# Linear attention between two normalisations: where the stores of chunks 28 and 29 stand in ScalarE's closing program

### What is the reference?

```python
def _linear_attention(x, Wq, Wk, Wv, Wo, bo):
    ...
    phi_q = jax.nn.elu(q) + 1.0
    phi_k = jax.nn.elu(k) + 1.0
    ...
    def step(carry, inp):
        S, z = carry
        pq_t, pk_t, v_t = inp
        S = S + pk_t[..., :, None] * v_t[..., None, :]
        z = z + pk_t
        num = jnp.einsum('bhd,bhde->bhe', pq_t, S)
        den = jnp.sum(pq_t * z, axis=-1, keepdims=True) + EPS
        return ((S, z), num / den)
    ...
    return out @ Wo.T + bo
...
            # end of the feed-forward block
            y = t + outs
            mu = jnp.mean(y, axis=-1, keepdims=True)
            var = jnp.var(y, axis=-1, keepdims=True)
            yn = (y - mu) * jax.lax.rsqrt(var + 1e-05) * ln_g + ln_b
...
x = x + 0.5 * _L0_ffn_ref(_layernorm(x, axis=-1), ...)
x = x + _L0_attn_ref(_layernorm(x, axis=-1), ...)
x = x + 0.5 * _L0_ffn_ref(_layernorm(x, axis=-1), ...)
```

### What does the change do?

The two calls of `store_y` stand later in ScalarE's closing program. That of chunk 28 moves from behind `fourth.v_half(0)` to behind the last high half of the split scores of chunk 30, b = 0. That of chunk 29 moves from behind `third.sums(1)` to behind the last high half of chunk 31, b = 1. Nothing else changes, neither the other engines' programs nor the loop.

```diff
@@ -938,7 +938,6 @@
                 fourth.attn_half(0)
                 fourth.q_half(1)
                 fourth.v_half(0)
-                fourth.store_y()
                 fourth.sums(1)
                 fourth.k_half(1)
                 fourth.attn_half(1)
@@ -955,6 +954,7 @@
                 third.split_a(0, 2)
                 fourth.s_half(1)
                 third.split_a(0, 3)
+                fourth.store_y()
                 third.exp_relu_k(0)
                 third.back_scale(0)
                 third.back_scale(1)
@@ -976,7 +976,6 @@
                 second.split_a(0, 0)
                 second.split_a(0, 1)
                 third.sums(1)
-                third.store_y()
                 third.v_half(0)
                 second.split_a(0, 2)
                 second.split_a(0, 3)
@@ -989,6 +988,7 @@
                 second.split_a(1, 1)
                 second.split_a(1, 2)
                 second.split_a(1, 3)
+                third.store_y()
                 second.attn_half(0)
                 second.sums(1)
                 second.attn_half(1)
```

### Where does the old version spend its time?

The page is one execution under the profiler, slowest core; times in us unless marked ns, Lnnn a source line. Parts: engine busy times, 40 slices in busy tenths (PEclk is TensorE's granted clock), DMA queues, the critical chain, the costliest instruction groups (busy, mean ns, idle before and its releaser), DMA issues.

```text
span 928.0 us, 29932 instructions
## 1 busy us (share of the span) xinstructions
PE 895.7 (97%) x10252; PEld 525.3 (57%) x10252; DVE 832.5 (90%) x1537; ACT 753.6 (81%) x1301; POOL 705.9 (76%) x869
## 2 busy tenths in 40 slices
PE   3999999999999999999999999999999999999985
PEld 2555555655555655555565555565555566555562
DVE  6989889999999999999999999999999999999686
ACT  5888878888888888888888888888888888888672
POOL 3268777789777778877778977777887777887572
PEclk9999999999999999999999999999999999999998
DMA  7576798776677766768767667776667876766882
GB/s 249 137 147 134 144 182 159 143 145 150 146 167 158 157 139 151 150 149 179 156 137 149 147 147 169 158 156 138 152 147 153 175 157 137 149 129 124 155 138 68
DMA packets 421564, 139.80 MB, mean 151 GB/s; under 512 B 402576, under 2 KB 402832, under 8 KB 421520
## 3 DMA queue, kind: packets, MB, share of 16 engines
q1 hardware_dynamic: 404496, 106.73, 61.1%
q10 hardware_dynamic: 17024, 32.51, 10.5%
HBM read 21.76 MB, written 16.78 MB: 42 GB/s over the span
## 4 chain that ended last, share of the span: by engine, by line
PE 86%; DVE 4%; DMA 4%; issue 3%; ACT 1%; POOL 1%; SPq 0%; DVEq 0%; ACTq 0%; POOLq 0%
PE PJ L1596 48%; PE PJ L1701 17%; PE AV L1675 7%; PE SC L1648 6%; PE AV L1687 5%; PE AV L1672 2%; DMA AT<-ATTN 2%; DMA X<-in_L_attn_x_dram 1%; DMA shift<-in_L_ffn_ln_b_dram 1%; DVE AM L1166 1%; DMA KS<-KN 1%; DVE TP L1290 0%; ACT A L783 0%; POOL X1BO L433 0%; DVE X L1126 0%
## 5 line engine op out<-in xcount | busy, mean ns | idle before, releaser
L1596 PE MATMUL PJ<-wT,XT 128*128 128x512 f16 x2304 | 525.2, 380 | 0.2
L1596 PEld LDWEIGHTS PJ<-wT,XT 128*128 128x128 f16 x2304 | 217.5, 98 | 244.4 <-issue 3.6
L500 POOL TENSOR_TENSOR A<-AM,A 128x512 f16<-128x512 f32 x252 | 288.2, 1163 | 31.3 <-ACT A L783 31.2
L1701 PE MATMUL PJ<-wT,AT 128*128 128x512 f16 x768 | 177.2, 380 | 1.0 <-DMA AT<-ATTN 0.9
L490 POOL TENSOR_SCALAR_AFFINE_SELECT AM<-AM 128x512 f32<-128x512 f32 x124 | 79.2, 638 | 114.3 <-ACT AM L770 114.3
L783 ACT ACTIVATE A<-AM 128x512 f16<-128x512 f32 x256 | 153.7, 632 | 13.7 <-POOL AM L490 10.1
L1675 PE MATMUL AV<-VN,A 128*128 128x33 f16 x3072 | 116.5, 178 | 0.0
L1701 PEld LDWEIGHTS PJ<-wT,AT 128*128 128x128 f16 x768 | 71.5, 98 | 79.5 <-DMA AT<-ATTN 2.5
L1672 PE MATMUL AV<-SS,QS 128*128 128x33 f16 x1024 | 111.8, 178 | 0.0
L1675 PEld LDWEIGHTS AV<-VN,A 128*128 128x128 f16 x3072 | 108.9, 96 | 3.8
L1166 DVE TENSOR_TENSOR AM<-SC,causal 128x512 f32<-128x512 f32 x132 | 90.0, 684 | 20.9 <-PE SC L1648 20.3
(11 more groups left out here) (113 smaller groups left out, 1521.0 us busy)
## 6 DMA issues: line engine op xcount, KB each, us to landing
out_dram<-Y ACTq DMA_DIRECT2D x31, 512.0 KB, 3.2
X<-in_L_attn_x_dram ACTq DMA_DIRECT2D x30, 512.0 KB, 3.4
X<-in_L_attn_x_dram SPq DMA_DIRECT2D x2, 512.0 KB, 8.0
A<-in_L_attn_Wk_dram SPq DMA_DIRECT2D x1, 1024.0 KB, 9.2
A<-in_L_attn_Wq_dram SPq DMA_DIRECT2D x1, 1024.0 KB, 11.5
QS<-in_L_attn_Wv_dram SPq DMA_DIRECT2D x1, 1024.0 KB, 15.6
XT<-XH SPq DMA_TRANSPOSE x64, 3.3
QS<-in_L_attn_Wo_dram SPq DMA_DIRECT2D x1, 1024.0 KB, 5.4
```

The source lines that it names most:

```text
L500: g.tensor_tensor(A[:, b, LO, hg], AM[:, k % 4], A[:, b, HI, hg], ALU.subtract).then_inc(a_lo.sem, 1)
L1596: ins = t_.matmul(PJ[b], XT[:, w, c, b * C:(b + 1) * C], wT[m_][:, m, c, :], start=(c, w, m) == todo[0], stop=(c, w, m) == todo[-1])
L1701: ins = t_.matmul(PJ[b], AT[:, b, w, c * C:(c + 1) * C], wT[3][:, m, c, :], start=(c, w, m) == todo[0], stop=(c, w, m) == todo[-1])
```

### What were the times without the change?

| what | value |
|---|---|
| time, median of 3 (lowest to highest) | 929.17 us (927.19 to 929.96) |
| span of the profiled execution | 928.0 us |
| PE / DVE / ACT / POOL busy, share of the span | 97% / 90% / 81% / 76% |
| share of the chain that ended last: PE, DVE, DMA | 86%, 4%, 4% |
| stores of Y from 855 us on, issue to landing, min / median / max | 2.0 / 2.4 / 5.6 us |
| granted TensorE clock, 862:864, 864:866, 866:868, 868:870 us | 1.00, 0.78, 0.50, 0.86 |
| granted TensorE clock, 900:902, 902:904, 904:906, 906:908 us | 1.00, 0.67, 0.50, 0.98 |
| mean share of DMA engines, 876:878, 878:880, 880:882, 906:910 us | 1.02, 0.87, 0.00, 0.00 |
| ScalarE idle ahead of the k activations of `third` (879.06 us), for PE | 3.01 us |
| ScalarE idle ahead of `second.attn_half(0)` (906.41 us), for DVE | 0.82 us |
| VectorE writes Y of chunk 29, b = 0, at; of chunk 30, b = 0 and 1, from | 884.23 us; 917.16 us |
| twelve matmuls of a projection at full clock (895.54 us) | 2.59 us |
| scores of chunk 31 begin at, b = 1; scores of chunk 30, b = 1 | 901.17 us; 884.04 us |
| KS transposes of chunk 30 (b = 1) and the next: issued from | 875.24 us |

### Did it help?

The kernel needs nearly the same time, 0.26% less.

The kernel after takes 926.62 us, the one before 928.67 us (medians of 20 runs each); the ratio is 0.9974, with a 95% interval of 0.9964 to 0.9984. By the ratio that is 2.4 us less (1.5 to 3.3); the two medians lie 2.05 us apart, within that interval. In the two profiled executions the span goes from 928.0 to 926.7 us. The execution after was already 1.39 us behind ahead of the first hole (the attention there ends at 865.15 us against 863.76; the QS transpose that the hole waits for was issued at 860.33 against 858.95, before either place of a moved store). So from there on it gained 1.39 + 1.3 = 2.7 us.

What follows compares the result with a forecast made beforehand. TensorE was taken to bound the closing program, with two holes waiting for QS transposes. The terms 1.8 + 0.7 + 1.2 - 0.5 = 3.2 us, all on TensorE's path, gave 926.0 us, 8 in 10 between 922.8 and 929.0.

Steps and rivals of the forecast that it cites:

- The wait: At the two larger TensorE holes, 1.40 us at 863.76 and 2.23 us at 898.94, the scores wait for a QS transpose.
- The term for chunk 29: Second hole: its store, issued at 895.29 almost wholly inside the QS transpose's flight, moves out; 1.8 us gained.
- undisturbed store: Support for the gain from a flight: such a store lands in 2.0 us, about what one can take from it.
- the distance from 6.8 to 4.7: Second hole: range of QS transpose flights in us, taken as support for the 1.8 us of chunk 29's store.
- The term for chunk 28: First hole: its store, issued at 862.25, 3.3 us after its transpose, most of which has moved; 0.7 us gained.
- The term for the clock: Behind both holes: a shorter hole may give back part of both dips of the granted clock, 1.2 us in all.
- The cost of the new place of chunk 28's store: The moved store meets the KS transposes issued from 875.24, needed for the scores at 884.04; minus 0.5 us.
- the way to slower that it feared: KS transpose lands over 3 us late, new hole with clock dip, old holes stay: 932.3 us; slower given 0.05.
- a gain over 0.3%: Whole kernel: faster by over 0.3% was given 0.52, within 0.3% 0.43, slower 0.05.
- ScalarE's program: No ScalarE time saved, since both store issues are covered by running activations.

### Why was the prediction right on the time, and where its sum was not?

"Flight" is the time from the issue of a transfer to its landing; a hole is time in which TensorE waits; a dip is a stretch at a granted clock of 0.50 (1.2 GHz). The "first hole" stands ahead of the scores at 865.16 us in the profile before, the "second" ahead of those at 901.17 us. QS and KS transposes are DMA transposes on SyncE's queue.

**Main cause.** The time fell by 2.4 us (1.5 to 3.3) because the 512 KB store of chunk 29 no longer runs while the last QS transpose of the kernel is in flight. With that store alone moved behind the transpose's landing the kernel took 0.9964 of the time before (0.9951 to 0.9977); the transpose landed 5.3 us after its issue instead of 6.8, and TensorE's hole ahead of the scores of chunk 31, b = 1, was 0.67 us instead of 2.23. With the store of chunk 28 alone moved the ratio was 1.0001 (0.9985 to 1.0016).

**The wait was named rightly.** The prediction held that the scores wait for a QS transpose. In each trace the issue plus the flight gives the start of the scores within 0.15 us: 894.30 + 6.8 = 901.1 (901.17) before, 895.66 + 5.2 = 900.9 (900.98) after, 894.78 + 6.9 = 901.7 (901.79) with the store issued only 1.2 us later relative to the transpose. The profile names no releaser for this wait ("issue"), so it had to be found by this sum. For the first hole the prediction used a flight of 6.2 us, the median of four transposes; that is the flight of another one (issued at 872.18 us), and the right one took 6.1 (858.95 + 6.1 = 865.05, scores at 865.16). The two are so close that the wait was still found.

**The term for chunk 29: 1.8 us predicted, 1.56 measured** (2.23 - 0.67). The size came out near, but neither of its two supports holds. The "undisturbed store" of 2.0 us is one of the small last stores, of 128 KB. The whole store of 512 KB issued at 918.67 us takes 2.8 us by its row in the profile before (`out_dram`, 918.5 to 918.8 us):

```profile
DMA to landing us min/median/max: 2.8/2.8/2.8
```

And the distance from 6.8 to 4.7 (2.1 us) compares the transpose with one issued at 888.54 us; without the store this one takes 5.2 us, not 4.7. That the two led to 1.8 is in part luck.

**The term for chunk 28 missed: 0.7 us predicted, 0.04 measured** (hole 1.40 to 1.36, flight 6.1 both times, and with this store alone moved the hole was 1.41). The prediction took the overlap of two flights, store issued 3.3 us into a transpose of 6.1, for a delay. Moving the same store 1.15 us closer to the transpose's issue (2.15 us behind it) made the hole only 0.2 us longer. The 6.1 us are there without any store, and a transpose issued 2.3 us earlier in the same queue stands ahead of it. The store did delay a transfer, but one that TensorE was not waiting for: the AT transpose issued next on SyncE's queue (862.30 us before) takes 4.7 to 5.1 us in the six profiles with the store near its old place and 3.4 and 3.5 us in the two with it moved away. What else sets the 6.1 us is open. The traces fit this reading: a store delays the last transpose of a backlog when it is issued before the transpose ahead of that one has landed. Store issued 2.6, 1.5 or, in the run with the store earliest, 7.3 us before that landing: the last flight is 6.8 to 6.9 us. Issued within 0.1 us of it or 1.2 us after it: 0.2 us or nothing. The store issued earliest also made the transpose ahead 1.7 us longer (7.9 for 6.2). That is a pattern of five placements at two places; the backlog itself was not varied, so it is shown as a pattern and not as a mechanism.

**The term for the clock: 1.2 us predicted, for both holes; 1.1 measured, at the second alone.** From the start of the scores behind the second hole to the end of the span it is 928.0 - 901.17 = 26.83 us before and 926.7 - 900.98 = 25.72 after. All of it arises in the first 13 us: from the first POOL piece of the last normalisation on (914.02 and 912.70 us) both have 14.0 us left. That difference is the dip to 0.50 that is gone. But a dip is not a fixed price of a hole. Behind the first hole, which the change leaves alone, the clock fell before and after (3.83 and 3.85 us for twelve matmuls) and did not in the profiles of the kernels with only chunk 29's store moved, with an eighth of it, and with it issued earlier (2.59 us each); one such hole was 1.38 us long, no shorter than the 1.36 of a profile that dipped. Behind the second hole the clock fell after holes of 2.23 to 2.36 us, and once, after 2.39 us, did not. The clock also differs where no edit reaches: from 22 to 24 us into the span it was 0.51 in the profile before and 1.00 in the one after. The Trainium skill, in "TensorE: Matmul & The Clock Gate", section "What's actually happening", calls the number of matmuls at the low clock at a kernel's start run-variable. These profiles show such a variation in the middle of a kernel as well: 3.83 us in one execution and 2.59 in another for the same twelve.

So of the measured 2.4 us (1.5 to 3.3) the 1.56 us of the hole are shown by profiles that repeat it: 2.23 to 2.39 us in the five with the whole store near its old place, 0.67 in both with it moved away. The 1.1 us of the clock are what this pair of profiles has, and how often a run gains them is open. The mean granted clock of all runs does not settle it: with the store of chunk 29 alone moved it is 0.9963 against 0.9946 for the kernel before, worth an estimated 0.0017 x 926 = 1.6 us, but with that store issued only a little later or earlier, which gained no time, it is 0.9951 and 0.9955 against 0.9943.

**The cost of the new place of chunk 28's store: 0.5 us predicted, none measured.** The KS transpose that it meets did get longer, 4.7 to 6.6 us (5.8 with this store alone moved; 4.4 to 5.7 in the other kernels that leave the store away from it). It lands at 876.38 + 6.6 = 883.0 us, 2.4 us before the scores of chunk 30, b = 1, begin at 885.41. The prediction charged a delay to a transfer that had the slack for it; the trace before had the landing (875.24 + 4.7 = 879.9) and the need (884.04 us), 4.1 us apart. For the same reason the way to slower that it feared, this transpose landing too late, did not come.

**Sum.** Predicted 1.8 + 0.7 + 1.2 - 0.5 = 3.2 us; the profiles give 1.6 + 0.0 + 1.1 - 0.0 = 2.7 us from the first hole on, the ratio 2.4. The total was near by luck: one gain that did not come (0.7) was set against one cost that did not come either (0.5). The forecast of 926.0 us also started from 929.17 us, the median of three runs; that of 20 is 928.67, from which the same 3.2 us would have given 925.5 against the 926.62 measured. And a gain over 0.3%, which the prediction held for slightly likelier than not, is not what the ratio shows (0.26%), though the interval, 0.16 to 0.36%, does not exclude it. ScalarE's program was rightly given nothing: both issues lay under running activations before.

**What the size of the store does.** With 64 of the 512 KB written at the old place (16 of the 128 rows, the others left out) the flight was 6.1 us, between 5.3 (no store) and 6.8 (all of it). An eighth of the bytes kept about half of the delay, 0.8 of 1.5 us. The Trainium skill, in "DMA: Bandwidth & Descriptors", section "Queues, rings and completion order", has each DMA engine take turns between its queues packet by packet. That the store delays the transposes of another queue at all agrees with it (6.8 against 5.3 us); why a small store costs so much more than its share of the bytes was not taken apart.

### What carries over to other kernels?

When an engine waits with no named releaser, add the flight of each DMA it could need to that DMA's issue; where the sum hits the end of the hole, look for what else is in flight. Where the transfer that the critical engine needs next queues behind another one, put a bulk store that nobody waits for after the landing, not just a little behind the issue: here 1.2 us later gained nothing, and the place after the landing gained 3.3 us (2.1 to 4.6) for that store alone. At the other place the same kind of overlap cost nothing that could be measured. Before crediting or charging an overlap, compare the landing with the time of need, and check whether the flight is any longer with the other transfer than without.

### What did the runs show of the hardware that was not expected?

- A store of 64 KB on ScalarE's queue made a transpose of SyncE's queue 0.8 us longer, one of 512 KB 1.5 us. With no transpose in flight a store of 512 KB lands in 2.8 us; in this backlog it took 5.6.
- With a store issued 2.0 us ahead of the transpose, 1.0 us behind or 2.2 us behind, the flight was 6.9, 6.8 and 6.9 us: the place within the backlog made no difference.
- The granted clock behind the first hole, 1.07 to 1.60 us long, fell to 0.50 in five of the eight profiles and stayed at 1.00 in three, with holes of 1.38 us on both sides. It is worth 3.83 - 2.59 = 1.2 us in the projection behind it alone.
